# TensorE loads a tile's two group numbers one tile sooner, into three fixed sets of registers

## The edit

Three pairs of registers are allocated by name. The load for tile c + 1 is issued in tile c, behind the transpose of the next input and ahead of the down projection, into the pair of its slot modulo 3. At the head of a tile, and ahead of the down projection, the numbers are taken from the pair by `snap`. The second load in the first tile of a round is gone, as is the load ahead of the last down projection. The arithmetic of the block is the same.

```diff
-            groups = {}
+            places = [[pe.alloc_register(f"group{i}_{r}") for i in range(2)] for r in range(3)]
+
+            def load_groups(c, slot):
+                for i in range(2):
+                    pe.reg_load(places[slot % 3][i], table[0:1, i, bass.ds(c, 1)])
+
+            def groups(slot):
+                return [pe.snap(r, min_val=0, max_val=N_GROUP - 1) for r in places[slot % 3]]
 
             def tile(c, slot, n):
-                groups[slot] = ga, gb = groups_of(pe, c)
+                ga, gb = groups(slot)
                 ring = slot % 2
                 pe.wait_ge(hT_lo_done, c + 1)
                 if not below(c, 1):
@@ -820,11 +827,13 @@
                 if not below(c, 1):
                     turn(c - 1, 1 - ring, 2)
                 input_turn(c + 1, (slot + 1) % RING, n if slot < 5 else n + 1)
+                load_groups(c + 1, slot + 1)
                 if not below(c, 1):
-                    ga, gb = groups_of(pe, c - 1) if slot == 3 else groups[(slot - 1) % RING]
+                    ga, gb = groups(slot - 1)
                     pe.wait_ge(prod_done, c * 4 + 2)
                     down(c - 1, ga, gb)
 
+            load_groups(0, 0)
             input_turn(0, 0, 0)
             each_tile(pe, tile)
             last = NTL - 1
@@ -833,7 +842,7 @@
             turn(last, last % 2, 1)
             turn(last, last % 2, 2)
             pe.wait_ge(y_step, last)
-            ga, gb = groups_of(pe, last)
+            ga, gb = groups(last)
             down(last, ga, gb)
```

## The computation

```python
h = _layernorm(x, axis=-1) * (1 + ca) + sa
x = x + ga * _L0_attn_ref(h, ...)
h = _layernorm(x, axis=-1) * (1 + cb) + sb
x = x + gb * _L0_ffn_ref(h, ...)
# in _L0_ffn_ref
_, gidx = jax.lax.top_k(group_scores, TOPK_GROUP)     # 2 of 4 groups for each token
_, topidx = jax.lax.top_k(masked, TOP_K)              # 6 experts, within the two groups
g = jnp.einsum('th,ehi->tei', x, w_gate)
u = jnp.einsum('th,ehi->tei', x, w_up)
eo = jnp.einsum('tei,eih->teh', jax.nn.silu(g) * u, w_down)
routed = jnp.einsum('te,teh->th', cw, eo)
shared = jax.nn.silu(x @ shared_w_gate) * (x @ shared_w_up) @ shared_w_down
anchor = jnp.einsum('tl,tlh->th', acw, ao)
out = routed + shared + ANCHOR_ALPHA * anchor
```

## The kernel as it stood

| what | value |
|---|---|
| time, median of 3 runs | 1520.56 us (1517.02 to 1520.89) |
| the profiled execution's own time | 1518.73 us |
| its span | 1517.0 us |
| PE busy over the span | 1395.9 us (92%) |
| DVE, ACT, POOL busy | 72%, 64%, 63% |
| 954 to 1509 us: PE busy | 532.23 of 555.00 us |
| the same stretch: DVE, ACT, POOL busy | 349.84, 200.13, 292.13 us |
| the same stretch: granted TensorE clock | 1.00 |

### Profiler output for the unedited kernel

How to read it: one execution, slowest core, us unless ns; L and a number is a source line. 1 busy time by engine, 2 the same in 40 slices (tenths; PEclk the granted TensorE clock), 3 DMA queues, 4 the chain that set the end, 5 groups by cost and what they waited for, 6 DMA issues and landing times.

```text
span 1517.0 us, 39368 instructions
## 1 busy us (share of the span) xinstructions
PE 1395.9 (92%) x11021; PEld 1185.5 (78%) x11022; DVE 1098.0 (72%) x4893; ACT 970.0 (64%) x3360; POOL 961.2 (63%) x2059
## 2 busy tenths in 40 slices
PE   6999999999999999999999941999999999999998
PEld 4787778777787777778778731888888888888887
DVE  4778888888888888888888744666666666666665
ACT  3998888888888888888888930333333333333332
POOL 2667676777867777676776765455555455555554
PEclk9999999999999999999999975999999999999999
DMA  8400111011011110101010011010111111111110
GB/s 188 128 27 23 40 22 42 22 36 29 22 42 22 37 27 24 41 23 42 23 33 28 23 37 26 26 37 26 31 36 30 36 33 37 29 32 36 36 32 7
DMA packets 76365, 55.86 MB, mean 37 GB/s; under 512 B 32736, under 2 KB 69955, under 8 KB 76225
## 3 DMA queue, kind: packets, MB, share of 16 engines
q1 hardware_dynamic: 65120, 35.75, 9.0%
q0 software_dynamic: 11104, 18.44, 4.6%
HBM read 37.00 MB, written 19.03 MB: 37 GB/s over the span
## 4 chain that ended last, share of the span: by engine, by line
PE 46%; POOL 32%; issue 9%; DVE 7%; ACT 4%; DMA 1%; SPq 0%; POOLq 0%; DVEq 0%
PE bank L789 11%; PE bank L425 8%; PE bank L426 7%; PE bank L427 7%; POOL vn L1183 7%; PE bank L777 6%; DVE s_sb L1667 5%; POOL token_ids L630 4%; PE bank L1393 3%; PE bank L1378 2%; ACT s_sb L1548 2%; POOL hmul L465 1%; POOL rstd L449 1%; POOL hmod L1168 1%; POOL rrms L1172 1%
## 5 line engine op out<-in xcount | busy, mean ns | idle before, releaser
L1548 ACT ACTIVATE s_sb<-s_sb,smin 128x256 f32<-128x256 f32 (+1 forms) x1024 | 454.3, 454 | 97.9 <-DVE smin L1667 97.8
L1667 DVE CUSTOM_DVE_ANT_0 s_sb<-bank,causal 128x256 f32<-128x256 f32 (+1 forms) x1024 | 293.7, 353 | 18.2 <-PE bank L1378 17.0
L1183 POOL TENSOR_TENSOR vn<-v_sb,rz 128x256 f32<-128x256 f32 x256 | 159.3, 622 | 169.6 <-DVE rz L1658 168.9
L845 ACT ACTIVATE act_sb<-bank 128x512 f32<-128x512 f32 x138 | 82.7, 599 | 256.4 <-PE bank L427 256.4
L425 PE MATMUL bank<-wgu_hi,hT_hi 128*128 (+1 forms) x483 | 183.0, 379 | 25.0 <-issue 22.0
L1378 PE MATMUL bank<-qk_sb 64*128 64x256 f32 (+1 forms) x2048 | 202.1, 337 | 2.2 <-DVE v_sb L1649 2.2
L1548 ACT ACTIVATION_READ_ACCUMULATOR s_sb<-s_sb,smin 128x1 f32 x1024 | 203.3, 199 | 0.0
L1393 PE MATMUL bank<-s_sb,vn 128*64 128x256 f32 (+1 forms) x2048 | 196.2, 334 | 0.5 <-POOL vn L1183 0.5
L1378 PEld LDWEIGHTS bank<-qk_sb 64*128 64x128 f32 x2048 | 166.1, 187 | 36.2 <-issue 21.8
L398 POOL TENSOR_TENSOR spare<-ones 128x1 f32<-128x1 f32 x264 | 71.2, 270 | 192.3 <-DVE y_sb L919 183.8
L886 DVE TENSOR_TENSOR prod_sb<-bank,act_sb 128x512 f32<-128x512 f32 x138 | 95.5, 692 | 132.5 <-PE bank L427 132.5
(11 more groups left out here) (231 smaller groups left out, 3418.5 us busy)
## 6 DMA issues: line engine op xcount, KB each, us to landing
mod_bc<-mod_table SPq DMA_DIRECT2D x32, 192.0 KB, 3.0
mod_bc<-mod_rows SPq DMA_DIRECT2D x32, 128.0 KB, 3.1
token_rows<-hrow SPq DMA_DIRECT2D x32, 128.0 KB, 2.6
token_rows<-x_all SPq DMA_DIRECT2D x32, 128.0 KB, 2.5
token_rows<-mod_bc SPq DMA_DIRECT2D x32, 128.0 KB, 2.7
stage<-in_L_attn_W_qkv_dram SPq DMA_DIRECT2D x1, 1536.0 KB, 8.5
token_rows<-cw SPq DMA_DIRECT2D x32, 48.0 KB, 1.7
ids_sb<-token_ids,place_sb POOLq DMA_INDIRECT x72, 2.7
```

Source lines behind the costliest of these rows:

```text
L1183: pool.tensor_tensor(vn[:, j % 4].rearrange("p k (h d) -> p k h d", d=DH), v_sb[:, :, j * P:(j + 1) * P].rearrange("p k (h d) -> p k h d", ...
L1548: ins = act.activation(s_sb[:, n, cols], s_sb[:, n, cols], ACT.Exp, bias=smin[:, n, k:k + 1], scale=-1.0, accum_out=zsum[:, j % 4, k, h:h ...
L1667: ins = dve.tensor_tensor_reduce(s_sb[:, n, cols], pS[j % 2 * 2 + h][:, cols], causal[:, cols], 1.0, 3e38, ALU.add, ALU.min, smin[:, n, k: ...
```

## On the chip

The edit saved 2.7% of the run time.

| what | before | after |
|---|---|---|
| time, median of 4 runs each | 1518.79 us | 1478.82 us (1475.77 to 1480.29) |
| ratio to before | | 0.9734, 95% interval 0.9711 to 0.9757 |
| span of the profiled execution | 1517.0 us | 1478.6 us |
| 960 to 1400 us: PE busy, of 440.00 us | 422.34 us | 440.00 us |
| granted TensorE clock in that stretch | 1.00 | 1.00 |

A forecast was written before the change was run, and what follows sets the result against it. The prediction took TensorE to bound the feed-forward's loop, idle only while its sequencer worked ahead of the gate. The 22.0 us of idle time less about 1.5 us gave a gain of 20.5 us: 1500 us forecast, range 1495 to 1509 us.

The forecast's parts named there:

- the 22.0 us that the profile marks as idle before the gate: TensorE's only idle time in the feed-forward's loop, ahead of a tile's first gate matmul: 0.27 us commonly, 0.68 at the turn.
- a rest at the turns: Where the loop turns, about 0.76 us of work against 0.6 hidden: 0.1 to 0.2 us may stay, 1 to 2 over 11 rounds.
- near 1.0 us for the work at the head: At a tile's head, two loads of about 0.30 us and some four pieces of register arithmetic up to 0.15 us each.
- hide 0.7 us: At a tile's head, matmuls already queued on TensorE cover about 0.7 us of the sequencer's work.
- the gap of a common tile would vanish: Before a common tile's gate, the idle 0.27 us should go once both loads stand ahead of the down projection.
- at most 0.35 us of work against 0.6 to 0.7 us: Left at the head after the move: register copies and perhaps addresses, less than the time the queue hides.
- The slack ahead of the down projection: The queue there absorbs both loads: in the loop's first tile the down projection starts 0.11 us after the transpose, without idle time.
- the late start of the down projection that was feared: Copies and loads outlast the queue: 0.3 us or more late in each of 69 tiles, about 1528 us; slower had chance 0.03.

## Review

### Why the prediction was wrong: the direction held, the size was half

**The cause of the gain.** In the feed-forward's loop TensorE was the limit, and between the down projection of one tile and the gate of the next it stood still while its sequencer loaded and prepared two group numbers. That work took 1.83 us from its first register instruction, at 1201.59 us, to the gate's first weights. Below are the view by source line of 1201.5 to 1203.2 us and, last, a line of the timeline, all of the kernel before:

```profile
L689 PEldq FUSED_REGOPS  x4: 42/98/151, 1201.6 to 1202.8; - x4
L689 PEldq TENSOR_LOAD <-table x2: 306/307/308, 1201.7 to 1202.5; - x2
L689 PEldq SEQ_ASSERT  x2: 18/18/18, 1202.3 to 1203.1; - x2
...
1203.42 0.19 PEld L425 LDWEIGHTS bank<-wgu_hi,hT_hi 128*128 128x128 f32 x1 [0.46 <-issue]
```

When it began, the down projection still had 1.33 us to run, so about 0.5 us showed in every common tile and 0.92 us where the loop turns. After the change nothing shows: 68 distances from the down projection's start to the next matmul fell from 199.9 to 161.6 us in all, and that is 38.2 of the 38.4 us by which the span fell.

**Which half of the change does it.** Either one brings nearly all of the gain. With the old place (the head of the tile) and the light loads the kernel took 1479.2 us; with the new place (ahead of the down projection) and the old, heavier loads 1476.4 us; with both new, in a repeat of the change beside those two, 1476.2 us. With both old, but in fixed registers, it took 1526.7 us, so fewer loads and fixed registers are not what helps. And with the light form at the old place, but four loads instead of two, it took 1529.0 us. It is a threshold: work of the sequencer costs only what goes beyond the time that TensorE still has in hand.

The work and the loss in this table are those of one common tile of each kernel:

| kernel | work at the head | beyond 1.33 us | lost in a common tile, measured | time |
|---|---|---|---|---|
| before | 1.83 us | 0.50 | 0.51 us | 1518.8 us |
| light, two loads at the head | 1.22 us | none | 0 | 1479.2 us |
| old form at the head, with copies | 1.95 us | 0.62 | 0.63 us | 1526.7 us |
| light, four loads at the head | 1.96 us | 0.63 | 0.65 us | 1529.0 us |

The light form gets under the threshold in a common tile, but not at the turn of the loop, where the branch adds 0.41 us. There it lost 0.34 us at each of ten turns, 3.4 us in all, and that is the advantage of the new place, 3.0 us between the two medians (1479.2 and 1476.2 us).

**The step that failed: the idle time was taken for the loss.** The prediction summed the 22.0 us that the profile marks as idle before the gate and took off 1.5 us for a rest at the turns, to forecast 1500 us. An idle time is counted from the end of the last record, and the records of matmuls overlap: 22 passes are shown as 2.62 us, but where nothing stands in between the gate matmul starts 2.38 us after the first of them. So each of some 68 gaps hid another 0.24 us, 16 us in all, and 22.0 plus 16 is the measured 38 us. The Trainium skill has a reason for such an overlap under "TensorE: Matmul & The Clock Gate", in "Step-by-step: what each phase is for": the drain of one matmul overlaps the fill of the next. The trace agrees: the records are 0.275 us long and start 0.11 us apart.

**The sequencer's work was put too low, the hidden part too.** The prediction added up durations to near 1.0 us for the work at the head, of which the matmuls already handed to TensorE would hide 0.7 us. It was 1.83 us against 1.33 us. The records of one head (1201.59 to 1203.42 us) sum to 1.17 us; the other 0.66 us lies between them, about 0.06 us for each of 11 to 12 instructions. The Trainium skill states in "Perfetto Trace Analysis", in "Sequencer-only Instruction (DRAIN, etc)", that the profiler reports only the execution of such an instruction, without fetch, decode and waits. The trace agrees: 0.06 us between records that wait for nothing. The prediction gave no source for its 0.7 us. With it the head's 1.0 us leave 0.3 us, close to the 0.27 us marked, so the rows gave no hint of either error. That the gap of a common tile would vanish came out right with more room than forecast: at most 0.35 us of work against 0.6 to 0.7 us was expected, and after the change it is 0.48 us (median, to the end of the first register work for the gate) against 1.33 us.

**The rest at the turn of the loop** was forecast at 0.1 to 0.2 us a round, over 11 rounds, and was 0: after the change the distance at each of the ten turns was 2.37 or 2.38 us. Without the loads the sequencer took 0.71 us there (median) from the start of the head to the end of its first register work for the gate, against 1.33 us in hand.

**The place got all the credit.** The prediction laid the gain to the moved loads alone. The lighter form, which is in the same diff, brings 38.7 us without the move (1517.9 to 1479.2 us).

**What held.** The slack ahead of the down projection was read rightly from the loop's first tile, which already did two loads there without a gap, and the late start of the down projection that was feared did not come: in all 68 tiles it starts 0.11 us after the transpose before it, as it did before the change, and in 960 to 1400 us TensorE is busy for 440.00 of 440.00 us.

**Where the 1.33 us come from** was not a question of how deep the queue is. The last three products of the down projection wait for ScalarE's copy of the last transposes, and the sequencer itself stands at that wait. In the tile of the kernel before whose down projection starts at 1200.54 us it had nothing on record from 1200.37 us until the copy was done. The copy on ScalarE (timeline, then the view by source line of 1201.32 to 1201.5 us on the sequencer):

```profile
1200.82 0.49 ACT L850 ACTIVATE hidT<-bank 128x384 f32<-128x384 f32 x1
```

```profile
L789 PEldq FUSED_REGOPS  x2: 46/46/46, 1201.3 to 1201.5; - x2
```

The copy ends at 1201.31 us and the sequencer's next record starts at 1201.34 us. Over all tiles the median distance is 0.037 us, in the kernel before, the kernel after and the four kernels that load at the head of the tile (its own numbers in light and in old form, the next tile's numbers, and four loads). Only with the old form at the new place, where the sequencer comes late by itself, is it 0.157 us. It then needs 0.25 us to hand on the last products and begins the next head at 1201.59 us, while the down projection runs to 1202.92 us. At the new place it is likewise released 0.057 us (median) after ScalarE's copy of the first four transposes, and has 1.99 us in hand, of which the old form with its copies uses about 1.87 us. No run moved ScalarE's copies, so this rests on the traces; and no kernel here used up more than the new place has in hand.

### What to carry to other kernels

Measure a gap between matmuls from start to start, against the same pair of instructions where nothing is in between; the idle time marked was only half of the loss here (0.27 of 0.51 us). Time a sequencer's work from its first record to the first matmul it releases, since its records left out over a third of it (0.66 of 1.83 us), and compare that with what TensorE still has in hand. If the excess is small, either a lighter form or a place with more in hand removes nearly all of it, and doing both adds little: 1479.2 us with the lighter form alone, 1476.4 us with the place alone and 1476.2 us with both, from 1517.9 us.

### What the runs showed of the hardware that was not expected

A load of a register from SBUF keeps the sequencer for about 0.36 us (0.30 us in its record and 0.06 us behind it), however far away the first use of the register is: loaded a tile ahead or just ahead of its use, the kernel took 1480.1 and 1479.2 us.

Bounds arithmetic and a check, for two numbers, made the head 0.61 us longer than the light form with its one copy (1.83 less 1.22), as much as nearly two loads.

A wait of the down projection on ScalarE's result held the sequencer, and with it the loads of the next tile, which had nothing to do with that result. At both places of the loads it was about 12 passes, 24 instructions with the weight loads, ahead of TensorE.

Its lead seems to have an end. In the common tiles of the kernel before it grew to 17 passes, 34 instructions with the weight loads, while the first eight products of the down projection were handed on, and stayed at 17: the sequencer's records, mostly 0.12 us apart until then, came 0.22 to 0.36 us apart. After the change the lead there was 15 passes at most, and they stayed about 0.12 us apart. The Trainium skill puts TensorE's queue at 64 entries ("Advanced Engine Details and Errata", "Engine Queue Depths"); the 34 are fewer, and what held the sequencer there no run tests.
